# Tokens on partitions in the down projection and the last FFN projection of a post-norm block

**Trace summary.** One profiled execution on the slowest core, in us unless ns is written; L12 is line 12 of the kernel. 1 busy time (PEld: TensorE's weight loads), 2 busy tenths in 40 slices (PEclk: granted clock), 3 DMA queues, 4 the chain that ended last, 5 costly groups with the idle time before them and its releaser, 6 DMA issues.

```text
span 4889.3 us, 55924 instructions; the slowest of 8 cores (4859.2 to 4889.3 us)
## 1 busy us (share of the span) xinstructions
PE 4645.6 (95%) x21038; PEld 2049.8 (42%) x21464; DVE 1851.9 (38%) x2349; ACT 1082.2 (22%) x902; POOL 211.2 (4%) x400
## 2 busy tenths in 40 slices
PE   6999999999899999999999899999998999999991
PEld 2444444444344444444444344443433344444440
DVE  0111111111399879942122221112224332234668
ACT  0111111111398688820000000000001111111110
POOL 0000000000000000000000000000000000000000
PEclk9999999999999999999999999999999999999995
DMA  8666666666755665555489987865553444446778
GB/s 144 145 134 134 130 143 136 131 133 134 191 119 119 151 157 116 113 117 124 107 188 237 233 190 192 194 147 134 127 136 84 78 76 75 74 77 125 183 184 269
DMA packets 275481, 694.17 MB, mean 142 GB/s; under 512 B 37392, under 2 KB 78352, under 8 KB 243984
## 3 DMA queue, kind: packets, MB, share of 16 engines
q0 software_dynamic: 59952, 353.83, 43.5%
q1 hardware_dynamic: 168032, 230.28, 15.2%
q10 hardware_dynamic: 47232, 106.45, 6.1%
HBM read 875.98 MB, written 168.30 MB: 214 GB/s over the span
## 4 chain that ended last, share of the span: by engine, by line
PE 79%; DMA 9%; DVE 8%; issue 2%; SPq 1%; ACT 0%; another core or an unknown queue 0%; DVEq 0%; ACTq 0%; POOL 0%; POOLq 0%
PE ring L328 23%; PE ring L394 18%; PE ring L350 16%; PE ring L423 6%; PE ring L429 6%; PE ring L464 6%; DMA rin<-xT 5%; DVE jd L619 5%; DMA tok<-ktok 2%; PE half L359 1%; PE ring L431 1%; PE ring L315 1%; DMA qin<-qscr 1%; DMA xtb<-xT 1%; DVE tin L857 1%
## 5 line engine op out<-in xcount | busy, mean ns | idle before, releaser
L350 PE MATMUL ring<-xtb,wring 128*128 128x512 bf16 x5394 | 1192.8, 381 | 28.9 <-DVE qo L693 22.8
L328 PE MATMUL ring<-xtb,wring 128*128 128x512 bf16 x5143 | 1129.9, 380 | 11.9 <-DMA wring<-wg 6.3
L350 PEld LDWEIGHTS ring<-xtb,wring 128*128 128x128 bf16 x5504 | 540.6, 98 | 681.3 <-issue 39.0
L328 PEld LDWEIGHTS ring<-xtb,wring 128*128 128x128 bf16 x5248 | 514.1, 98 | 627.7 <-issue 10.2
L515 ACT ACTIVATE ja<-tok,thr 128x6272 int8<-128x6272 f16 x120 | 662.7, 5522 | 194.6 <-DMA tok<-ktok 92.2
L619 DVE TENSOR_SCALAR_CACHE_REDUCE jd<-tok,thr 128x4736 uint8<-128x4736 f16 x120 | 616.9, 5141 | 60.0 <-DMA tok<-ktok 59.8
L529 ACT ACTIVATE sqt<-ro 128x512 f32<-128x512 f32 x128 | 80.6, 630 | 1888.7 <-DVE ro L799 1611.5
L394 PE MATMUL ring<-pb,wring 128*128 128x512 bf16 x2007 | 442.0, 380 | 17.8 <-DVE pb L732 15.7
L394 PE MATMUL ring<-pc,wring 128*128 128x512 bf16 x2005 | 450.7, 381 | 5.2 <-issue 3.2
L602 DVE CAST sst<-gs 128x512 bf16<-128x512 f32 x172 | 74.9, 435 | 980.5 <-ACT gs L486 965.1
L799 DVE TENSOR_TENSOR ro<-rin,ring 128x512 f32<-128x512 f32 x192 | 131.6, 687 | 784.0 <-PE ring L394 682.7
(11 more groups left out here) (102 smaller groups left out, 1961.6 us busy)
## 6 DMA issues: line engine op xcount, KB each, us to landing
wring<-wg POOLq DMA_DIRECT2D x86, 1024.0 KB, 9.3
wring<-wu POOLq DMA_DIRECT2D x86, 1024.0 KB, 8.4
rscr<-ro ACTq DMA_DIRECT2D x256, 256.0 KB, 8.0
wring<-wd POOLq DMA_DIRECT2D x64, 1024.0 KB, 9.8
wring<-w POOLq DMA_DIRECT2D x86, 576.0 KB, 6.6
rin<-rscr SPq DMA_DIRECT2D x192, 256.0 KB, 6.8
wring<-w POOLq DMA_DIRECT2D x32, 736.0 KB, 7.9
wring<-wd POOLq DMA_DIRECT2D x32, 704.0 KB, 11.4
```

The costliest lines, as they stand in the source:

```text
L328: mm = h.matmul(bank(u)[:], wring[:, w % 4, kc * 128:(kc + 1) * 128], xtb[:, kc, hf_ * N:(hf_ + 1) * N], start=(kc == 0), stop=(kc == KC - 1))
L350: mm = h.matmul(bank(u)[:], wring[:, w % 4, kc * 128:(kc + 1) * 128], xtb[:, kc, hf_ * N:(hf_ + 1) * N], start=(kc == 0), stop=(kc == KC - 1))
```

**Timings so far.**

| what | value |
|---|---|
| time, median of 3 | 4888.24 us (4887.03 to 5062.93) |
| profiled execution | 4891.2 us, its span 4889.3 us (slowest core) |
| spans of the cores | 4859.2 to 4889.3 us |
| mean granted TensorE clock | 0.981 to 0.984 |
| PE busy | 4645.6 us, 95% |
| DVE busy | 1851.9 us, 38% |
| ACT busy | 1082.2 us, 22% |
| DMA | 694.17 MB moved, mean 142 GB/s |

**Reference program.**

```python
# x: (2, 4096, 4096) float32; I = 11008
s = silu(x @ w_gate.T)
s = where(|s| is among the I/2 smallest of its row, 0, s)
x = layernorm(x + (s * (x @ w_up.T)) @ w_down.T)
# FFN: w = tile(wq, (1, 4)), so base = sum over four quarters
def qlora(x, wq, A, B): return x @ tile(wq, (1, 4)).T + 0.5 * (x @ A.T @ B.T)
h = silu(qlora(x, w1q, a1, b1)) * qlora(x, w3q, a3, b3)
x = layernorm(x + qlora(h, w2q, a2, b2))
# both layernorms over the 4096 features, without scale or offset, eps 1e-5
```

**Modification.** In D and W the roles of the operands are exchanged: a 128x128 block of the activations (128 tokens) is stationary and 512 columns of the weights move, so that results have tokens on partitions. A block is 512 output columns times 8 token tiles, each in its own PSUM bank; the weights of a block come in pieces of up to 8 (D) or 6 (W) tiles of I, and pieces are passed through twice, for token tiles 0 to 3 and 4 to 7 (in the last block of the third segment and of W: once for tiles 0 and 1 together and then for each tile alone). Sums for the norms are taken along the free axis, by `accum_out` of VectorE's add and of ScalarE's Square; the products with the low-rank inputs a1 and a3 become four VectorE operations per tile against rows broadcast to all partitions. The normed FFN input is transposed on TensorE, as Q stays as it was. Q's weights have a ring of their own. For W, r is loaded once into 64 places on chip, four of them unused ends of the weight ring's buffers, and is updated there, normed there, half of it by ScalarE, and stored from there. All masks of a segment are made in the first 32 of the 64 units of the segment before it.

```diff
 CD = 4736
 CA = I - CD
 BITS = 15
-LAST = 4
+TT = T // 128
+HB = D // N
+PIECE = 8
+W2P = [(0, 6), (6, 6), (12, 6), (18, 5)]
+QS = 5
 EPS_LN = 1e-5
...
+    def groups_of(b, final):
+        return singles if final and b == HB - 1 else pairs
+
     for seg in range(3):
-        for ht, h in d_order[seg]:
-    q_order = ([(t, 0) for t in range(4)] + [(t, 1) for t in range(4)]
-               + [(t, h) for t in range(4, IT) for h in range(2)])
+        for b in range(HB):
+            for t in range(TT):
+                unit(("D", seg, b, t), t)
+                if seg == 2 and b == HB - 1:
+                    if 2 <= t <= 5:
+                        unit(("T", t - 2), t - 2)
+                    if t == 5:
+                        unit(("TA", 0), 0)
...
-              + [("Q", t) for t in range(IT)] + [("W", ht) for ht in range(HT)])
+              + [("D", s, b, p) for s in range(3) for b in range(HB)
+                 for p in range((SEGS[s][1] + PIECE - 1) // PIECE)]
+              + [("W", b, p) for b in range(HB) for p in range(len(W2P))])
     p_at = {x: k for k, x in enumerate(panels)}
+
+    inner = [x for x in panels if (x[0] == "D" and x[3] < (SEGS[x[1]][1] - 1) // PIECE
+                                   and not (x[1] == 2 and x[2] == HB - 1))
+             or (x[0] == "W" and x[2] < len(W2P) - 1 and x[1] < HB - 1)]
+    i_at = {x: k for k, x in enumerate(inner)}
...
+
+        place = ([r2x[:, i, :] for i in range(4, 16)] + [r2s[:, i, :] for i in range(10)]
+                 + [r2w[:, i, 1536:2048] for i in range(4)]
+                 + [r2x[:, i, :] for i in range(4)] + [r2x[:, i, :] for i in range(16, 32)]
+                 + [r2k[:, i, :] for i in range(19)])
+        EARLY = 26
+
+
...
-            def stats_mm(ht, hf_):
-                k = r_at[(2, ht, hf_)]
-                h.wait_ge(v_r, k + 1)
-                h.matmul(half[hf_][0:34, :], a13[:, ht, :], ro[:, k % 4, :],
-                         start=(ht == 0), stop=(ht == HT - 1)).then_inc(p_stat, 1)
-
-            def norm1_mm(hf_):
-
-                h.wait_ge(v_stsb, hf_ + 1)
-                h.matmul(half[hf_][:], sel[0:34, :], stsb[0:34, hf_ * N:(hf_ + 1) * N],
-                         start=True, stop=True)
-                u = at[("E", hf_)]
+            def block_mm(kind, final, b, pieces, key, moving, after):
+                groups = groups_of(b, final)
+                for g, tiles in enumerate(groups):
+                    for p, (k0, nk) in enumerate(pieces):
+                        w = p_at[key + (p,)]
+                        h.wait_ge(d_w[w % 4], w_landed(w))
+                        for t in tiles:
+                            u = at[kind + (b, t)]
+                            if p == 0:
+                                free_bank(h, u)
+                            for k in range(nk):
+                                mm = h.matmul(bank(u)[:], moving(k0 + k, t),
+                                              wring[:, w % 4, k * N:(k + 1) * N],
+                                              start=(k0 + k == 0),
+                                              stop=(p == len(pieces) - 1 and k == nk - 1))
+                            if p == len(pieces) - 1:
+                                mm.then_inc(p_unit, 1)
+                                after(t)
+                            elif g == len(groups) - 1 and t == tiles[-1] and key + (p,) in i_at:
+                                mm.then_inc(p_piece, 1)
+
...
+
+            def transpose_x(t):
+                u = at[("T", t)]
+                h.wait_ge(v_xf, t + 1)
                 free_bank(h, u)
-                h.wait_ge(v_acc, acc_of(2, HT - 1, hf_))
-                h.matmul(bank(u)[:], onesD[:], sacc[:, hf_ * N:(hf_ + 1) * N],
-                         start=True, stop=True).then_inc(p_unit, 1)
-
-            moving = [pa, pb, pc]
+                for j in range(KDF):
+                    mm = h.transpose(banks16[bank_of[u]][:, j * 128:(j + 1) * 128], xfb[:, t % 2, j, :], ident[:])
+                mm.then_inc(p_unit, 1)
+
+            def transpose_a(g):
+                u = at[("TA", g)]
+                h.wait_ge(v_xa, 4 * g + 4)
+                free_bank(h, u)
+                for i in range(4):
+                    mm = h.transpose(banks16[bank_of[u]][:, i * 128:(i + 1) * 128],
+                                     xab[:, i, :, :].rearrange("p c r -> p (c r)"), ident[:])
+                mm.then_inc(p_unit, 1)
+
...
-                            norm1_mm(0)
+                pieces = [(k, min(PIECE, ni - k)) for k in range(0, ni, PIECE)]
+                for b in range(HB):
+                    def after(t):
+                        if seg == 2 and b == HB - 1 and t >= 2:
+                            transpose_x(t - 2)
+                            if t == 5:
+                                transpose_a(0)
+
+                    block_mm(("D", seg), seg == 2, b, pieces, ("D", seg, b),
+                             lambda k, t: stationary[seg][:, k, t * 128:(t + 1) * 128], after)
 
 
...
+            def square(tile, total, **shift):
+                nonlocal squares
+                if squares:
+                    h.wait_ge(a_sq, squares)
+                h.activation(ajunk[:], tile, AF.Square, accum_out=total, **shift).then_inc(a_sq, 1)
+                squares += 1
+
...
+            def keep_t(t):
+                u = at[("T", t)]
+                h.wait_ge(p_unit, u + 1)
+                h.copy(xf[:, :, t * 128:(t + 1) * 128],
+                       banks16[bank_of[u]][:].rearrange("p (j c) -> p j c", j=KDF)).then_inc(a_xft, 1)
+
...
-            def add_squares(k, acc):
-                seg, ht, hf_ = r_order[k]
-                h.wait_ge(a_sq, k - 2 * 64 + 1)
...
+            def norm(n, t, total, total_sq):
+                c = slice(t, t + 1)
+                h.tensor_reduce(ssum[:, n, c], total[:, t, :], axis=AX.X, op=ALU.add).then_inc(v_step, 1)
+                settle()
+                h.tensor_scalar_mul(m1[:, n, c], ssum[:, n, c], 1.0 / D).then_inc(v_step, 1)
...
+            def ffn_input(t):
+                c = slice(t, t + 1)
+                h.tensor_scalar_mul(m4[:, c], m1[:, 0, c], 4.0).then_inc(v_step, 1)
+                settle()
+                if t >= 2:
+
+                    h.wait_ge(p_unit, at[("T", t - 2)] + 1)
+                h.tensor_scalar(xfb[:, t % 2, :, :].rearrange("p j c -> p (j c)"),
+                                xff[:, t, :, :].rearrange("p j c -> p (j c)"), m4[:, c], rstd[:, 0, c],
+                                op0=ALU.subtract, op1=ALU.mult).then_inc(v_xf, 1)
+
+                h.tensor_reduce(d4[:, t, :], dots[:, t, :, :], axis=AX.X, op=ALU.add).then_inc(v_step, 1)
+                settle()
+                h.scalar_tensor_tensor(asum[:, 1, :], asum[:, 0, :], m1[:, 0, c], d4[:, t, :],
+                                       op0=ALU.mult, op1=ALU.subtract).then_inc(v_step, 1)
+                settle()
+                if t == 4:
+                    h.wait_ge(p_unit, at[("TA", 0)] + 1)
+                h.tensor_scalar(xab[:, t % 4, 0:2, 0:2],
+                                asum[:, 1, :].rearrange("p (c r) -> p c r", r=2), rstd[:, 0, c], -0.5,
+                                op0=ALU.mult, op1=ALU.mult).then_inc(v_xa, 1)
 
 
...
             for k in range(N_D):
-                seg, ht, hf_ = r_order[k]
-                if seg < 2 and k % 2 == 0:
-                    mask(k // 2)
-                if k == 64 + 8:
+                seg = k // 64
+                b, t = divmod(k % 64, TT)
+                if seg < 2 and k % 64 < 32:
+                    mask(32 * seg + k % 64)
+                if k == 2 * 64 - 1:
                     h.memset(xa2sb[:], 0.0).then_inc(v_step, 1)
                     settle()
-                if k == 2 * 64:
-                    h.wait_ge(p_asum, 1)
-                    h.tensor_scalar_mul(asum[0:34, :], half[1][0:34, 0:1], -float(D)).then_inc(v_asum, 1)
-                u = at[("D", seg, ht, hf_)]
+                u = at[("D", seg, b, t)]
+                if seg == 2 and t == 0:
+
+                    h.wait_ge(d_ar, 16 * (b + 1))
+                    h.tensor_reduce(asum[:, 1 if b else 0, :], ar[:], axis=AX.X, op=ALU.add).then_inc(v_step, 1)
+                    settle()
+                    if b:
+                        h.tensor_add(asum[:, 0, :], asum[:, 0, :], asum[:, 1, :]).then_inc(v_step, 1)
+                        settle()
                 h.wait_ge(p_unit, u + 1)
                 h.wait_ge(d_rin[k % 4], 16 * (k // 4 + 1))
                 room_for_r(k)
-                h.tensor_tensor(ro[:, k % 4, :], rin[:, k % 4, :], bank(u)[:], op=ALU.add).then_inc(v_r, 1)
-                if seg == 2:
+                if seg < 2:
+                    h.tensor_tensor(ro[:, k % 4, :], rin[:, k % 4, :], bank(u)[:], op=ALU.add).then_inc(v_r, 1)
+                else:
+                    h.scalar_tensor_tensor(ro[:, k % 4, :], rin[:, k % 4, :], 1.0, bank(u)[:],
```

(211 more changed lines are left out.)

349 lines of the change are left out of this document (148 added, 201 removed).

**Outcome.** The edit saved 2.8% of the run time.

The changed kernel takes 4754.24 us in the median, the kernel before it 4887.64 us in the same runs: ratio 0.9723, 95% interval 0.969 to 0.9756, faster by 2.8%. (Some executions of every kernel here took place at a lower clock on one or both dies; every ratio leaves them out, and the medians, which hold them, are moved by at most 2.2 us.) The profiled execution has a span of 4752.2 us against 4889.3.

A forecast was written before the change was run, and what follows sets the result against it. The prediction took TensorE to bound the changing stages and DMA, 98% busy, the tail; its terms summed as 4888 - 75 + 7 - 75 + 6 - 16 + 30 + 10 = 4775 us, range 4715 to 4880.

The forecast's parts named there:

- the end: After TensorE stops: 105 us bound by DMA; with r kept on chip about 30 us, so 75 us saved.
- the fp32 sums on TensorE for the first norm: Removed from TensorE: 67.9 us in 128 records, with the smaller fp32 products around them about 75 us saved.
- the two large terms: The shorter tail after TensorE stops, 75 us saved, and the fp32 work removed from TensorE, about 75 us saved.
- The FFN starts about 25 us late: After the third segment's last block, where norms join VectorE's passes: 25 us against 9.5 + 9.1 now, 6 us lost.
- Masks in the first half of each segment take away the 15.7 us wait on pb, and cost 30 us: Early masks: 16 us gained from the wait on pb, 30 us lost as their loads double there, DMA already 86% busy.
- Pieces of the weights that come too late in their ring: Weight pieces landing late in their ring were to cost 10 us.
- The strongest way to the other side: 2 MB pieces, freed only in a block's second pass, stall each of 16 four-piece blocks about 10 us: 4935 us.
- 72 transposes: Added to TensorE: 72 transposes of 128x128, about 7 us lost.

**Why the prediction was right, and where its terms were off.**

The kernel went from 4887.64 to 4754.24 us, and the gain has two main causes, each of them shown. First, the end: in the kernel before, 110.4 us passed after TensorE's last bf16 matmul, in the changed one 27.2. Transfers bound most of that stretch, as the prediction said: from 4800 us on the DMA engines were 98% busy, after 42% in the 20 us before. With one of VectorE's two passes left out of it the old kernel gained only 4 us (4882.65 against 4886.39), and with most of the reading back of r left out too it came to 4841.76. Of what was saved, 30 us come from starting the output within the last block: with that start held until TensorE's end the changed kernel took 4784.46 us instead of 4754.24. The prediction had 75 us for the whole; the profiles show 83.2. Of the 8 us between, 5 are its later edge (it counted 105 us, from the end of the last fp32 sums), and 3 that the output ends 27 us behind TensorE and not 30.

The stores run at 339 to 341 GB/s in the last block, with all eight cores at the same work. The Trainium skill gives about 358 GB/s as one core's share of the memory (HBM Reference, Specifications (TRN2)). The stores agree with that; in the old kernel's tail with one pass a window of 20 us moved 400 GB/s in loads and stores, which is above it, in a stretch in which, each core by its own start, three of the others had all but ended (52 to 164 GB/s).

Second, the fp32 sums on TensorE for the first norm. The prediction took their 67.9 us and some small ones, 75 us in all, for time on the path. With 62 of the 64 sums made one column wide the old kernel lost 51.8 us of that group's busy time and 49 us of its time (4837.13 against 4886.39), so busy time there was time of the kernel, nearly all of it. In the trace one such sum of 512 columns takes 1.05 us against 0.216 us for a bf16 matmul. The Trainium skill says that true fp32 takes four passes through the array (FP8 and Floating Point Precision, TensorE Precision Notes); the trace shows somewhat more than four, 4.9 times the bf16 matmul.

What was given back was judged less well. In the first two segments 14 us were to be lost and the slowest core gained 12; at the FFN's start 6 were to be lost and it was 15. With the tail's 8 us these errors partly cancel, and the sum came out at 4775 instead of 4754 us. So the mechanisms of the two large terms were right, and that the total was missed by 21 us only is in part luck.

- "The FFN starts about 25 us late", 6 us worse than before: mis-sized. TensorE's waits for normed and copied tiles are 34.0 us (28.2 + 5.8) against 18.6 (9.5 + 9.1), so 15.4 us worse. The prediction counted VectorE's passes and left out that their broadcast operand, the low-rank inputs' rows, has a single buffer, whose reload at the last block lands 19 us after it is asked for. With the rows loaded once for the whole segment the kernel took 4732.05 us, 22 less.
- "Masks in the first half of each segment take away the 15.7 us wait on pb, and cost 30 us" (pb holds the masked activations of the second segment): the net, a loss of 14 us, is what the changed kernel with the masks made in every second unit again suggests (4739.47 us, 14.8 less), but neither half is right, and that they add up to it is luck. The cost is about 16 us in the first segment, and the second shows no wait at all. And by its time that kernel does not wait for pb either; something else in the change seems to have removed the wait. It was no fixed one: in the profile of the kernel before, TensorE waited for pb 14.9 to 20.1 us on six cores, 5.5 on core 3 and not at all on core 4. So the first segment took 304.0 us on core 4 and up to 328.7 on the others, and 315.0 to 324.0 in the changed kernel: the slow cores gained there, and the fastest lost. The traces point to the loads of the low-rank inputs: the kernel before fetched them at the start of D in 8-byte runs, 8,341 packets under 512 B between 2455 and 2490 us on the slowest core against 363 after, the transfers crept at 6 to 14 GB/s for 6 us, and VectorE waited 22.0 us for a mask's operands, against 10.4. By core this goes along: cores 3 and 4 had the shortest such waits, 12.5 and 13.0 us, the others 19.0 to 29.9. But core 4 had the creeping too (8 and 4 GB/s for 4 us), and no run took it apart, so the cause is argued, not shown.
- Pieces of the weights that come too late in their ring, 10 us: 6.4 us of waits in D and 2.5 in W, as sized. The strongest way to the other side, that TensorE stalls 10 us in each of 16 blocks, did not come about: pieces of D land 13.6 us after issue instead of 9.8, but TensorE waited for a piece only four times, 8.9 us in all.
- 72 transposes, 7 us: 6.1 us busy.

So of the 137 us, the tail gave 83 and the third segment 39, after some 40 us of waits and transposes there; the first two segments gave 12 on the slowest core, where the masks were to cost 14.

**What to carry to other kernels.**

Small fp32 matmuls beside a full TensorE cost nearly their full busy time here (49 of 51.8 us), and sums along the free axis, most of which ride on passes that VectorE and ScalarE make anyway, take them off it. What ends a kernel is best found by asking which of transfers and engine would remain if the other were halved: here VectorE was 86% busy in the tail, and half of its passes were worth 4 us. A single-buffered operand of an engine with slack cost nothing here until the one block in which the next stage waits for that engine (VectorE waited 111.2 us for its reloads, and without seven of the eight the kernel was 22 us faster). A second buffer should remove that wait; it was not tried.

**What was not expected of the hardware.**

Two loads of 32 KB each in runs of 8 bytes, most of 8,341 packets under 512 B, went with a core's whole traffic at 6 to 14 GB/s for 6 us, while its DMA engines were 36 to 67% busy (kernel before, slowest core; columns as in the windows above):

```profile
2468.00:2470.00 2.00, 1.95 (x10) 0.90 (x10) 0.00 (x0) 0.00 (x0) 0.00 (x0) 1.00 0.55 8
2470.00:2472.00 2.00, 2.00 (x10) 0.87 (x9) 0.00 (x0) 0.00 (x0) 0.13 (x1) 1.00 0.36 6
2472.00:2474.00 2.00, 2.00 (x11) 0.91 (x10) 0.00 (x0) 0.00 (x0) 0.40 (x1) 1.00 0.67 14
```

The changed kernel, which loads these rows in long runs and later, shows nothing of the kind at that place. The reload of 1,024 KB in the third segment's last block took 18.9 us to land, against a median of 12.1, while five weight panels of the FFN, asked for before it, were landing; the segment's first such load took 20.2 us with none of them under way, so what stretches it stays open.
